# The first group's four weight rests on GpSimd instead of VectorE, and SyncE's loop turned by one step

### What does this kernel compute?

```python
def _L0_rec_ref(x0, x, W, b):
    outer = x0[:, :, None] * x[:, None, :]
    out = jnp.einsum('bfp,ofp->bo', outer, W) + b
    return out[:, :, None]
```

### Which lines change?

The four wl rests of the first group move from VectorE's stream to GpSimd's, which had no work in this block, and are counted on a semaphore of their own. `wl_ready` so counts from group 1 on. SyncE issues group 1's weight loads ahead of its loop, and the loop begins with group 2.

```diff
 def splits_ready(g, j):
-
+    return (g - 1) * PIECES + j // PIECE + 1
+
+
+def wh_splits_ready(g, j):
     return len(FIRST_STEPS) + g * PIECES + j // PIECE
...
-            with sync.Fori(1, GROUPS - 1, 2) as g:
+            for slot in range(PIECES):
+                sync.wait_ge(first_wl_ready, len(FIRST_STEPS) + slot)
+                load_w(1, slot)
+            with sync.Fori(2, GROUPS - 1, 2) as g:
+                load_next_x0(g, 0)
                 load_group(g)
-                load_next_x0(g + 1, 0)
+                load_next_x0(g + 1, 1)
                 load_group(g + 1)
-                load_next_x0(g + 2, 1)
-            load_group(GROUPS - 1)
...
             def next_wl(g, j):
 
-                dve.wait_ge(wh_ready, splits_ready(g, j + 1))
+                dve.wait_ge(wh_ready, wh_splits_ready(g, j + 1))
                 w_rest(0, PIECE, (j + 1) // PIECE % PIECES)
...
             for u in range(len(UNITS)):
                 if u == 0:
                     unit_product(0)
-                if u < len(FIRST_STEPS):
-                    dve.wait_ge(wh_ready, u + 1)
-                    w_rest(*FIRST_STEPS[u], 0)
...
                 unit_rest(u)
-                if u == SPLIT_SECOND:
-                    dve.wait_ge(wh_ready, splits_ready(0, PIECE))
-                    w_rest(0, PIECE, 1)
             next_wl(0, CHUNKS - 1)
...
+        @block.gpsimd
+        def _(pool):
+            def w_rest(j0, j1, slot):
+
+                nc.gpsimd.tensor_tensor(wl[:, slot, j0:j1], w_raw[:, slot, j0:j1],
+                                        wh[:, slot, j0:j1].bitcast(f32),
+                                        ALU.subtract).then_inc(first_wl_ready, 1)
+
+
+            for i, (j0, j1) in enumerate(FIRST_STEPS):
+                pool.wait_ge(wh_ready, i + 1)
+                w_rest(j0, j1, 0)
+            pool.wait_ge(wh_ready, wh_splits_ready(0, PIECE))
+            w_rest(0, PIECE, 1)
+
...
             for u, (j, first, last) in enumerate(UNITS):
 
                 if u < len(FIRST_STEPS):
-                    pe.wait_ge(wl_ready, u + 1)
+                    pe.wait_ge(first_wl_ready, u + 1)
                 if u == SECOND_PIECE:
-                    pe.wait_ge(wl_ready, splits_ready(0, PIECE))
+                    pe.wait_ge(first_wl_ready, len(FIRST_STEPS) + 1)
```

More of the change, by code:

```diff
@@ L106, in build @@
     wh_ready = nc.alloc_semaphore("wh_ready")
+    first_wl_ready = nc.alloc_semaphore("first_wl_ready")
     wl_ready = nc.alloc_semaphore("wl_ready")
```

### What does the profiler show before the change?

How to read it: one execution, slowest core, us unless ns; L and a number is a source line. 1 busy time by engine, 2 the same in 40 slices (tenths; PEclk the granted TensorE clock), 3 DMA queues, 4 the chain that set the end, 5 groups by cost and what they waited for, 6 DMA issues and landing times.

```text
span 713.2 us, 7738 instructions
## 1 busy us (share of the span) xinstructions
PE 702.9 (99%) x3082; PEld 578.3 (81%) x3082; DVE 612.9 (86%) x319; ACT 282.3 (40%) x179; POOL 0.2 (0%) x4
## 2 busy tenths in 40 slices
PE   8899999999999999999999999999999999999997
PEld 5688888888888888888888888888888888888885
DVE  6899999988888898888888889888898988888851
ACT  4444443343344334433433443343334334433421
POOL 0000000000000000000000000000000000000000
PEclk9999999999999999999999999999999999999999
DMA  8920202002010110202002020020101201000003
GB/s 258 411 97 30 90 29 89 29 29 88 29 59 29 50 68 29 88 0 88 29 29 88 0 88 29 29 88 29 59 29 32 86 29 64 24 29 0 1 1 118
DMA packets 11672, 44.16 MB, mean 62 GB/s; under 512 B 1424, under 2 KB 1680, under 8 KB 9744
## 3 DMA queue, kind: packets, MB, share of 16 engines
q1 hardware_dynamic: 11088, 43.00, 17.3%
q10 hardware_dynamic: 576, 1.05, 0.5%
HBM read 41.94 MB, written 2.10 MB: 62 GB/s over the span
## 4 chain that ended last, share of the span: by engine, by line
PE 96%; DMA 2%; SPq 1%; DVE 0%; issue 0%
PE acc L351 96%; DMA x_rot<-x_rows 2%; SPq L142 1%; SPq L140 0%; SPq L146 0%; DVE z L270 0%; DVE zl L279 0%; DVE x_rot L343 0%; SPq L134 0%
## 5 line engine op out<-in xcount | busy, mean ns | idle before, releaser
L192 ACT CAST zh<-z 128x2048 fp32r<-128x2048 f32 x120 | 229.9, 1916 | 382.3 <-PE acc L351 348.0
L261 DVE TENSOR_TENSOR zl<-z,zh 128x2048 fp32r<-128x2048 f32 x120 | 275.0, 2291 | 72.4 <-ACT zh L192 72.4
L351 PE MATMUL acc<-zh,wl 128*128 128x512 f32 x1024 | 279.3, 390 | 2.0 <-ACT zh L217 2.0
L351 PE MATMUL acc<-zh,wh 128*128 128x512 f32 x1024 | 279.3, 390 | 0.0
L253 DVE TENSOR_TENSOR z<-x_rot 128x2048 f32<-128x2048 f32 x120 | 274.4, 2287 | 0.0
L351 PE MATMUL acc<-zl,wh 128*128 128x512 f32 x1024 | 256.9, 390 | 2.1 <-DVE zl L279 2.1
L351 PEld LDWEIGHTS acc<-zl,wh 128*128 128x128 f32 x1024 | 192.4, 188 | 43.4 <-DVE zl L279 3.5
L351 PEld LDWEIGHTS acc<-zh,wl 128*128 128x128 f32 x1024 | 192.3, 188 | 42.8 <-DVE wl L285 2.8
L351 PEld LDWEIGHTS acc<-zh,wh 128*128 128x128 f32 x1024 | 192.6, 188 | 40.0
L285 DVE TENSOR_TENSOR wl<-w_raw,wh 128x1024 fp32r<-128x1024 f32 (+2 forms) x34 | 39.4, 1158 | 0.2
L183 ACT CAST wh<-w_raw 128x1024 fp32r<-128x1024 f32 (+2 forms) x34 | 33.9, 998 | 5.6 <-DMA w_raw<-w_pieces 5.6
(11 more groups left out here) (2 smaller groups left out, 0.2 us busy)
## 6 DMA issues: line engine op xcount, KB each, us to landing
w_raw<-w_pieces SPq DMA_DIRECT2D x31, 512.0 KB, 3.3
x_rot<-x_rows SPq DMA_DIRECT2D x15, 1024.0 KB, 4.8
x_rot<-x_rows SPq DMA_DIRECT2D x13, 512.0 KB, 13.5
x_rot<-x_rows SPq DMA_DIRECT2D x10, 256.0 KB, 6.2
out_t<-x_rot ACTq DMA_DIRECT2D x4, 256.0 KB, 3.4
out_t<-x_rot SPq DMA_DIRECT2D x4, 256.0 KB, 3.5
w_raw<-w_pieces SPq DMA_DIRECT2D x2, 128.0 KB, 4.7
w_raw<-w_pieces SPq DMA_DIRECT2D x1, 256.0 KB, 6.1
```

The lines of the kernel that those rows point to most:

```text
L192: nc.scalar.copy(zh[:, j % RING, :], z[:, j % RING, :]).then_inc(zh_ready, 1)
L261: nc.vector.tensor_tensor(zl[:, j % RING, :], z[:, j % RING, :], zh[:, j % RING, :].bitcast(f32), ALU.subtract).then_inc(zl_ready, 1)
L351: return nc.tensor.matmul(acc[:, h, cols(n)], wj, zz[:, j % RING, cols(n)], start=start, stop=stop)
```

### How long did it take before?

| | |
|---|---|
| time, median of 3 runs | 715.23 us (714.67 to 715.49) |
| span of the profiled execution | 713.2 us |
| TensorE (PE) busy | 702.9 us, 99% |
| VectorE (DVE) busy | 612.9 us, 86% |
| ScalarE (ACT) busy | 282.3 us, 40% |
| GpSimd (POOL) busy | 0.2 us, 4 instructions |
| wl rests (line 285) | 34, 39.4 us, mean 1158 ns |
| idle of TensorE before line 351's products | 2.0 us until zh, 2.1 us until zl |

### What happened to the run time?

Run time stayed within half a per cent, up by 0.18%.

The changed kernel takes 716.12 us (median; 715.72 to 716.8) against 714.88 us for the kernel before in the same comparison: ratio 1.0018, 95% interval 1.0012 to 1.0024, so 1.24 us slower (0.9 to 1.7 us). The span of the profiled execution grew by 1.5 us, from 713.2 to 714.7 us. Over all executions on record its median is 712.8 us for the kernel before and 714.3 us for the changed one, which is 1.5 us too; the time outside the span fell from 2.0 to 1.8 us, in the kernels of the experiments as well, and why it did is not shown. The busy times hardly moved (TensorE 702.9 us in both); GpSimd has 5.9 us. VectorE, which lost four rests of together 2.8 us, is busy for 613.7 us after 612.9 us.

A forecast was written before the change was run, and what follows sets the result against it. TensorE, busy 99% of the span, was taken to bound the kernel. First three rests 0, fourth rest +1.0 us with the engines taking turns, SyncE's turned loop 0: 716.2 us, range 714.8 to 717.6.

The forecast's parts named there:

- The total: Whole kernel: 716.2 us, range 714.8 to 717.6; faster by over 0.2% 0.05, within 0.2% 0.65, slower 0.30.
- The engines take turns: At the fourth rest, GpSimd's time replaces the 1.14 us in VectorE's stream; +1.0 us, called likelier, no number given.
- running side by side: Rival at the fourth rest: VectorE gains 1.14 us, TensorE only some 0.1 us; called less likely, no number given.
- at memory: What VectorE and GpSimd were said to take turns at during the fourth rest, under the +1.0 us case.
- The length of GpSimd's rest: Fourth rest, priced by no row: sum 0 at VectorE's pace; at twice that, 2.3 us, TensorE ends 1.1 us later.
- Which of the two goes first: GpSimd's fourth rest against the zl at 25.03 us: 1.1 us later otherwise, 1.6 us if GpSimd is ahead of it.
- the dearer variant: GpSimd's fourth rest ahead of the zl at 25.03 us: 27.3 + 1.2 - 26.9 = 1.6 us; no chance given.
- The first three rests at 0: Before TensorE's wait for input rows: the wait swallows up to 1.6 us of any delay to the first units; 0.
- SyncE's turned loop at 0: SyncE's weight loads: the turned loop issues the same loads in the same order; 0.

### Why was the prediction nearly right?

The main cause of the 1.24 us: GpSimd's fourth rest, a 128x1024 subtraction of 2.42 us, went ahead of VectorE's zl of unit 9 and held it up, so that this zl took 3.42 us in place of 1.22 us and ended at 28.48 us in place of 26.25 us. TensorE had only 0.63 us of slack there: it took this zl at 28.54 us in place of 26.88 us. With the fourth rest put back on VectorE the kernel took 714.74 us (before: 714.82 us); with the fourth rest alone on GpSimd it took 716.17 us.

- **The total.** 716.2 us was predicted, 716.12 us measured. As a difference, about +1.0 us was forecast from 715.23 us, and +1.24 us came out from the 714.88 us that the kernel before took in the comparison. The outcome is within 0.2%, at its upper end; the interval reaches 0.24%. That the totals meet within 0.1 us is in part luck: the starting point was 0.35 us above the later median, and the difference 0.24 us too small.
- **The engines take turns.** This was called likelier than running side by side, and it holds: the zl ended at 28.48 us, 1.08 us behind GpSimd's end at 27.40 us. The alternative, by which TensorE would have gained some 0.1 us, does not.
- **What they take turns at.** The prediction said "at memory", which was too wide. When GpSimd only wrote tiles of the same size for 1.85 us at the same place, VectorE's instructions beside it kept 1.22 us and the kernel took 714.37 us. So the conflict is not one of any two instructions at memory; it came with a GpSimd subtraction, which reads, beside VectorE's subtraction with two inputs in SBUF. That it is the reading and not the arithmetic is argued, as no run separates the two. The Trainium skill (SBUF — State Buffer, Who interferes with whom) states that such a pair contends, and that a GpSimd instruction that only writes does not. Both halves agree with this case: 3.42 us beside the subtraction, 1.22 us beside the fill.
- **The length of GpSimd's rest.** No row of before had it; twice VectorE's pace, 2.3 us, was assumed. The trace has 2.42 us against VectorE's 1.22 us, a factor of 2.0. The Trainium skill (GPSIMD Engine Reference, Elementwise — side-by-side cycle accounting) gives 4497 ns for 2048 columns of a float32 addition, by which 1024 would take some 2.25 us as an estimate; the 2.42 us is close, and up to 0.16 us of it may be waiting, as VectorE's z, which ran when the rest began at 24.98 us, ended at 25.14 us.
- **Which of the two goes first.** This is the term that was mis-sized. The +1.0 us leaned on GpSimd's turn falling behind the zl of unit 9, at 1.1 us, with 1.6 us for a turn ahead of it as the dearer variant; no row of before could tell the order. GpSimd went ahead, in the changed kernel and again with the fourth rest alone (zl 3.43 us). The dearer variant's sum (GpSimd's end at 27.3 us, 1.2 us for the zl, less the 26.9 us at which TensorE took it before: 1.6 us) met the 1.66 us by which TensorE was late there; 0.14 us came back as the next zl no longer made it wait, and 1.52 us stood at the end of the profiled execution. The measured difference of 1.24 us is smaller than the 1.5 us of the spans by a shorter time outside the span, which no run explains.
- **The first three rests at 0.** Right. On GpSimd the third took 1.82 us, of which some 0.6 us, as an estimate, went by behind VectorE's z that began with it at 10.30 us, and VectorE's next zl took 1.76 us instead of 0.69. TensorE began that weight step 0.80 us later, and its wait for rows before 20.98 us shrank from 1.60 to 0.80 us. Nothing was left of it behind. The room was smaller than that looks: with the fourth rest put back on VectorE, in an execution whose clock was low at the start as in the profile before, 0.39 us of that wait were left.
- **SyncE's turned loop at 0.** Right within the interval: with the loop turned and the fourth rest on VectorE the kernel took 714.74 us, a ratio of 0.9996 (0.9987 to 1.0005).

### What carries over to other kernels?

Moving an elementwise instruction from a full VectorE to an idle GpSimd need not relieve VectorE: here, with two operands in SBUF on both engines, GpSimd's 2.42 us stood in VectorE's stream in place of the 1.14 us that the rest takes there at VectorE's pace. It cost nothing ahead of a wait that VectorE and TensorE had anyway (here for the rows that arrive at 19.1 and 21.6 us). Where TensorE followed closely, it cost what went beyond the slack: 2.23 us of delay, less 0.63 us of slack, is 1.6 us. So look up, for the place of each moved instruction, how far the consumer of VectorE's next result trails. Two fills on GpSimd in place of the fourth rest, which read nothing, ran beside VectorE for nothing (VectorE's 1.22 us stayed, and the kernel took 714.37 us).

### What was not expected of the hardware?

- A stream of VectorE instructions without a gap did not keep GpSimd out. Its rest began at 24.98 us, while VectorE's z ran, and it came in ahead of the zl, whose zh had been ready since 23.95 us; with the fourth rest alone on GpSimd it was the same (24.35 us, and a zl of 3.43 us from 24.43 us). The waiting shows only as a long record of that zl (3.42 us, no idle time before it). In a table of idle times this stall is not to be seen; it is in the longest duration against the median, as in this view of the zl tile after, from 23 to 32 us (least, median and greatest duration in ns):

```profile
L285 DVE TENSOR_TENSOR zl<-z,zh x4: 1212/1217/3424, 22.8 to 31.8; 128x1024 fp32r<-128x1024 f32 x4
```

- The granted clock of TensorE fell near the start in some profiled executions and not in others, and the later end does not go with it. From 6 to 13 us it was 0.76 on average in the kernel before and with the fourth rest put back on VectorE: both fell to the lower of the two levels, 1.2 GHz (0.50 from 8.50 to 9.90 us, products of 128x512 at 0.63 us, against 0.39 us at 2.4 GHz). It stayed at 1.00 in the changed kernel and with the fourth rest alone on GpSimd. In all four TensorE had come from ten warm-up products and a wait, of 2.00 and 2.22 us in the first two, of 1.47 and 1.70 us in the others; why the clock fell in two of them is not shown. With GpSimd filling tiles in place of the fourth rest the clock reads 1.00, yet the first products, behind a wait of 2.24 us, took 0.63 us, so the reading is not to be trusted alone. The changed kernel thus had the faster clock at its start and still the later end.
